# Counts z in fp16, turned by one fp16 product, and the permutation of spilled rows behind the sums of the second chunk

## The chip, the core and the metric

The kernel runs on one core of one Trainium2 chip. The metric is the device time of one execution in microseconds (us). Engines are named TensorE (PE; its weight loads are PEld), VectorE (DVE), ScalarE (ACT), GpSimd (POOL) and SyncE (SP).

## What is computed

A graph layer with a normalisation in front. Each of 6250 nodes has 64 features; each of 200000 edges has a source, a destination (the edges are sorted by destination) and one of 16 relations.

```
h = jnp.maximum(_layernorm(x, axis=-1), 0.0)
h_src = feat[src]
for r in range(num_rels):
    mask = etypes == r
    msg = msg + h_src * mask[:, None].astype(feat.dtype) @ weight[r]
out = jax.ops.segment_sum(msg, dst, num_segments=feat.shape[0])
x = x + out
```

## The kernel before

In a prologue the kernel normalises x, splits h into three bf16 parts (tile parts) and writes a table of h times every weight to DRAM, which fetched edges read later.

Most edges (144 groups of 896) take the sorted way. Two groups form one step n, 72 steps in all, and a step has three chunks c = 0, 1, 2 of its 17 source ranges. For a step the kernel

- compares and ranks its edges by source range (sort_ranges, sort_slots, sort_values on VectorE, sort_ranks on TensorE),
- permutes them into slots by one-hot products (sort_permute, L1250); ScalarE copies the result to z_sb (take_z, L649): z holds for each slot a row within the source range (part 0) and a key of relation and target (part 1),
- turns part 0 by a transpose (sort_turn, L1285); ScalarE copies it to rel_row (L655), SyncE writes it to DRAM and reads it back to all partitions (write_rel, spread_rel), and VectorE compares it with the node ids: source hots (L996),
- compares part 1 with an iota, one column of z_sb as the scalar of each compare: key hots (key_hots, L1007),
- gathers the source rows by products of parts and source hots (gather, L1334); ScalarE copies them to bf16 messages (L708),
- sums them by key by products of messages and key hots (sum_sorted, L1352), one chunk behind the gather; ScalarE copies the sums out (L725) and every second step they are weighed with the relations' weights (weigh, L1376).

The sorting of step n + 2 and n + 3 runs beside the gathers and sums of step n. Everything of the sorting on TensorE shares the PSUM bank ps[6], so the order of its writers and readers is kept by semaphores: s_zev counts the copies of z, s_xzev the copies of spilled rows, s_rread the reads of ranks.

Edges that find no slot are spilled. Every two steps (w = n // 2; call this a double step) VectorE makes hots for them (sort_spilled, L869, spill_hot), TensorE permutes them (permute_spilled, L1279), ScalarE copies the result (spill_z, L669), VectorE makes a table row and a window of it (spilled_rows, L908 to L914), GpSimd fetches those rows (fetch_spilled, L558), and weigh uses them.

The edges left (93 sums of six tiles) are fetched from the table by GpSimd's indirect DMAs (L571), 555 of them, and summed by TensorE (sum_gathered, L1390) in steps that a planner sets. TensorE gives GpSimd one sign (s_go) for each call at places that the planner picks. All 591 calls wait on these signs in the order of one queue.

The order on TensorE is a written one: in each chunk gather, then sort_permute (c = 1), rank_spilled and sort_turn (c = 2), then the sums of the chunk before, then permute_spilled, sum_gathered, sort_ranks (c = 2) and weigh (c = 1). ScalarE and VectorE follow written orders of their own; SyncE's and GpSimd's queues are in order too.

Of the kernel before, what the change touches and what calls it, by code (L numbers as in the profile page):

```python
# [8 lines left out]
F16 = mybir.dt.float16  # L9
BF16 = mybir.dt.bfloat16  # L10
I32 = mybir.dt.int32
ALU = mybir.AluOpType
ACT = mybir.ActivationFunctionType
AX = mybir.AxisListType.X
P = 128
# [14 lines left out]
def gnn_program(nc, x, src, dst, etype, weight, out):  # L30
# [11 lines left out]
    NS, SJ, TP, SQ, SK, SW, GR = 144, 8, 112, 17, 3, 17, 4  # L42

    WINS = 4
    CAP, HJ = P // WINS, 2 * SJ // WINS
    XC = P // 2
    NPR, PT = NS // 2, 2 * SJ
# [54 lines left out]

    def spill_placed(n, c):

        return n // 2 if c == 0 and n % 2 == 0 else None

    def banks_of(n, c):
        return range(*CHUNKS[c])
# [126 lines left out]
    with ctx:  # L235
# [28 lines left out]
        win_x = sb("win_x", [P, 2, TARGETS])  # L264
        iota_own = sb("iota_own", [P, TARGETS])
        spreadv = sb("spreadv", [P, PT, 2, SQ], F16)
        z_sb = sb("z_sb", [P, 3, 2, SQ])
        rel_row = sb("rel_row", [SQ, 2, P], F16)
        iota_key = sb("iota_key", [P, R * SW], F16)
        iota_slot = sb("iota_slot", [P, P], F16)  # L270
# [227 lines left out]
        def _(pool):  # L498
# [4 lines left out]
            pool.memset(ones[:, :], 1.0).then_inc(s_const, 1)  # L503
            pool.memset(tri[:, :], 1.0).then_inc(s_const, 1)
            pool.memset(tri_own[:, :], 1.0).then_inc(s_const, 1)
            pool.wait_ge(s_const, 3)
            pool.affine_select(out=tri_own[:, :], in_=tri_own[:, :], compare_op=ALU.is_ge, fill=0.0, base=0,
                               pattern=[[1, P]], channel_multiplier=-1).then_inc(s_const, 1)
            pool.affine_select(out=tri[:, :], in_=tri[:, :], compare_op=ALU.is_gt, fill=0.0, base=0,
# [4 lines left out]
                pool.iota(tile[:, :], pattern, base=base, channel_multiplier=per,  # L514
                          allow_small_or_imprecise_dtypes=True).then_inc(s_const, 1)

            pool.wait_ge(s_const, 10)
            pool.memset(vals[96:P, :, :, :], -1.0).then_inc(s_const, 1)
            pool.wait_ge(s_const, 11)
            for a in range(WINS):  # L520
                own = slice(a % 2 * HJ, a % 2 * HJ + HJ)
                pool.memset(vals[:, a // 2::2, own, 4:5], float(a * SW)).then_inc(s_const, 1)
            pool.wait_ge(s_const, 15)
            for c in (2, 3):
                a, b = LN[c]
                pool.wait_ge(s_cent, c + 1)
# [74 lines left out]
        def _(act):  # L601
# [12 lines left out]
            def take_turned(n):  # L614

                which, a, b = n // 2, n % 2 * HJ, (HJ, SJ)[n % 2]
                if n == 0:
                    act.wait_ge(s_const, 11)
                act.wait_ge(s_turn_s, n + 1)
                seen = ps[6 + n % 2][0:TP, 0:(b - a) * NSA].rearrange("p (j s) -> p s j", s=NSA)  # L620
                to = vals[0:TP, 0:NSA, a:b, (0, 1, 3)[which]]
                act.copy(to, seen).then_inc(s_turned_s, 1)
# [130 lines left out]
        def _(dve):  # L753
# [99 lines left out]

            def sort_ranges(g):
                if g == 0:
                    dve.wait_ge(s_const, 15)
                    dve.wait_ge(s_turned_s, 2)
                else:
                    dve.wait_ge(s_vals, g)
                    dve.wait_ge(s_ranked, g)  # L860
                qids = vals[:, 2 * g:2 * g + 2, :, 0:1].rearrange("p s j v -> p (s j) v").to_broadcast([P, PT, SQ])
                dve.tensor_tensor(ranges[:, :, :], qids, repeat(iota_range[:, :], PT), ALU.is_equal).then_inc(s_ranges, 1)
# [40 lines left out]
            def spilled_rows(w):  # L903

                b = w % 2
                dve.wait_ge(s_xzev, w + 1)
                z = spill_z[:, b, :].rearrange("p (o v) -> p o v", o=1).to_broadcast([P, 2, 5 * 2])
                step(dve.tensor_tensor(spill_terms[:, :, :], z, spill_coef[:, :, :], ALU.mult))  # L908
                if w >= 2:
                    dve.wait_ge(s_gx[b], 16 * (w // 2))  # L910
                    dve.wait_ge(s_fl, w - 1)
                step(dve.tensor_reduce(spill_sum[:, :], spill_terms[:, :, :], AX, ALU.add))
                dve.tensor_copy(spill_row[:, b:b + 1], spill_sum[:, 0:1])
                step(dve.tensor_scalar(win_x[:, b, :], iota_own[:, :], spill_sum[:, 1:2], -1.0, ALU.subtract, ALU.is_equal))  # L914
                dve.nop(nofuse=True).then_inc(s_xwin, 1)
# [154 lines left out]
            for n in range(NPR):  # L1070
                ahead, sorting = n + 1 < NPR, n + 2 < NPR
                adds = add_sums(n - 2) if n >= 2 else iter(())
                if sorting:
                    sort_slots(n + 2)
                    sort_values(n + 2)
                    next(adds, None)
                    if n + 3 < NPR:
                        sort_ranges(n + 3)
                        next(adds, None)
                if ahead:  # L1080
                    for k in range(SK):
                        source_hots(n + 1, k)
                        next(adds, None)
                    key_hots(n + 1, 0)
                    next(adds, None)
                if n % 2 == 0:
                    spilled_rows(n // 2)
                if ahead:
                    key_hots(n + 1, 1)
                    next(adds, None)  # L1090
                for m in sums_in[n + 1] if ahead else ():
                    gathered_hots(m)
                    next(adds, None)
                if ahead:
                    key_hots(n + 1, 2)
                for _ in adds:
                    pass
                last_supers(n)
                if n % 2 == 1 and sorting:
                    sort_spilled((n + 1) // 2)  # L1100
                if n == NPR - 3:

                    step(dve.tensor_reduce(excess[:, 2:3], spill_rank[:, :, :, :].rearrange("p w c o -> p (w c o)"), AX, ALU.max))
                    step(dve.tensor_scalar(excess[:, 2:3], excess[:, 2:3], float(-XC), None, ALU.add))
                    dve.tensor_reduce(excess_max[:, :], excess[:, :], AX, ALU.max).then_inc(s_excess, 1)
                if n == NPR - 2:
                    dve.wait_ge(s_excessT, 1)
                    step(dve.tensor_reduce(flag[:, :], ps[6][0:1, 0:P], AX, ALU.max))
                    dve.tensor_scalar(flag_int[:, :], flag[:, :], 0.0, None, ALU.max).then_inc(s_flag, 1)
# [53 lines left out]
        def _(pe):  # L1163
# [58 lines left out]
            def sort_ranks(g):  # L1222
                if g - 3 in TURNS_AT:
                    pe.wait_ge(s_turned_b, TURNS_AT.index(g - 3) + 1)
                if g == 0:
                    pe.wait_ge(s_turned_s, 6)
                    pe.wait_ge(s_const, 15)
                pe.wait_ge(s_ranges, g + 1)
                if g >= 1:
                    pe.wait_ge(s_relrow, g)  # L1230
                if g >= 2 and g % 2 == 0:
                    pe.wait_ge(s_scopy, g // 2)
                pe.matmul(ps[6][:, 0:PT * SQ], tri[:, :], ranges[:, :, :].rearrange("p c q -> p (c q)"), start=True, stop=False)
                to = ps[6][:, 0:PT * SQ].rearrange("p (s j q) -> p s j q", s=WINS, j=HJ)
                of = ranges[:, :, :].rearrange("p (s j) q -> p s j q", j=HJ)
                for j in range(HJ - 1):
                    n = HJ - 1 - j
                    earlier = of[:, :, j:j + 1, :].to_broadcast([P, WINS, n, SQ])
                    last = pe.matmul(to[:, :, j + 1:, :], ones[:, :], earlier, start=False, stop=j == HJ - 2)  # L1239
                last.then_inc(s_ranked, 1)  # L1240

            def sort_permute(g):
                pe.wait_ge(s_slots, g + 1)
                pe.wait_ge(s_vals, g + 1)
                if g >= 2 and g % 2 == 0:
                    pe.wait_ge(s_xzev, g // 2)
                values = spreadv[:, :, :, :].rearrange("p (a j) v q -> p a j (v q)", j=HJ)
                slots = slot_hot[:, :, :].rearrange("p (j a) z -> p j (a z)", j=HJ)
                for j in range(HJ):
                    last = pe.matmul(ps[6][:, 0:WINS * 2 * SQ].rearrange("p (a c) -> p a c", a=WINS), slots[:, j, :],  # L1250
                                     values[:, :, j, :], start=j == 0, stop=j == HJ - 1)
                last.then_inc(s_z, 1)
# [18 lines left out]

            def permute_spilled(w):
                pe.wait_ge(s_shot, w + 1)
                pe.wait_ge(s_rread, min(2 * w + 3, NPR))
                if w >= 1:
                    pe.wait_ge(s_xzev, w)
                slots = spill_hot[:, :, :].rearrange("p (j a) z -> p j (a z)", j=PT)
                for j in range(PT):
                    last = pe.matmul(ps[6][:, 480:480 + 5 * 2].rearrange("p (a v) -> p a v", a=2), slots[:, j, :],  # L1279
                                     vals[:, GR * w + j // SJ:GR * w + GR:2, j % SJ, :], start=j == 0, stop=j == PT - 1)  # L1280
                last.then_inc(s_xz, 1)

            def sort_turn(g):
                pe.wait_ge(s_zev, WINS * (g + 1))
                pe.transpose(ps[6][0:SQ, 0:P], z_sb[:, g % 3, 0, :], ident[:, :]).then_inc(s_relT, 1)  # L1285

            piece(0)
            for i in range(PAIRS + 1):
# [182 lines left out]
```

## Time and profile before

| what | us |
|---|---|
| median of 3 runs | 935.9 (933.46 to 937.21) |
| the profiled execution, its own time | 934.32 |
| its span, first to last instruction | 932.6 |
| TensorE busy | 853.6 |
| VectorE busy | 814.3 |
| GpSimd busy | 648.0 |
| ScalarE busy | 500.1 |

The profile is of one execution, at a mean granted TensorE clock of 0.978. An engine's busy time is the union of its instructions; the idle time in front of an instruction is put down to what ended it, and "issue" is idle time that ends with nothing that the profile shows. The steps run from about 99 us on; before lies the prologue, behind 919 us the output.

### The profile page before, as it was taken

The page shows a single profiled execution, that of the slowest core. Times are in us where ns is not written, and L with a number is a line of the kernel's source. Part 1 is how long each engine was busy: PE and PEld are TensorE (multiplying, and loading weights), DVE is VectorE, ACT ScalarE, POOL GpSimd, SP SyncE. Part 2 cuts the span into 40 slices and gives each one's busy share as a digit, 9 for nine tenths or more (in the row PEclk, how much of TensorE's full clock was granted, in tenths as well). Part 3 has the DMA queues.
Part 4 walks back from the last instruction along what each step waited for, and adds up shares of the span by engine and source line. Part 5 has one row for each costly group of instructions (what it writes and reads, how often), then busy time and mean ns, then how long its engine had stood idle before and what let it go on. Part 6 is the DMA issues. An engine that isn't in the chain of part 4 may idle for free.

```text
span 932.6 us, 53664 instructions
## 1 busy us (share of the span) xinstructions
PE 853.6 (92%) x22645; PEld 717.8 (77%) x22645; DVE 814.3 (87%) x2834; ACT 500.1 (54%) x1510; POOL 648.0 (69%) x626
## 2 busy tenths in 40 slices
PE   4879899889999989999989989999999999899995
PEld 1334788778888878888878878888888888788785
DVE  6587899999988999899997997998998998799884
ACT  3688655455555545555555555555555555355451
POOL 4150377777777777777777777777777777777760
PEclk9889999999999999999999999999999999899998
DMA  8769533223223222222322222223222332233212
GB/s 249 306 263 360 200 77 81 73 75 92 77 74 94 77 77 76 76 79 76 76 76 77 76 77 77 77 76 77 77 77 76 86 90 78 53 94 83 76 50 70
DMA packets 42491, 95.11 MB, mean 102 GB/s; under 512 B 15316, under 2 KB 15318, under 8 KB 42250
## 3 DMA queue, kind: packets, MB, share of 16 engines
q1 hardware_dynamic: 22428, 70.10, 21.6%
q0 software_dynamic: 18912, 19.40, 11.2%
q8 instruction: 180, 2.95, 1.3%
q10 hardware_dynamic: 910, 2.16, 0.8%
q14 instruction: 61, 0.50, 0.2%
HBM read 64.01 MB, written 27.60 MB: 98 GB/s over the span
## 4 chain that ended last, share of the span: by engine, by line
PE 54%; DVE 20%; issue 10%; DMA 10%; ACT 3%; POOL 2%; DVEq 1%; SPq 0%; ACTq 0%
PE ps L1334 19%; PE ps L1352 16%; DVE u L1007 7%; PE ps L1376 7%; DMA u<-rel_dram 5%; PE ps L1390 3%; DVE u L996 3%; PE ps L1191 2%; DMA rel_dram<-rel_row 2%; DMA u<-table,row_idx 2%; POOL u L571 2%; PE ps L1250 2%; PE ps L1279 2%; DVE spill_hot L869 1%; ACT u L640 1%
## 5 line engine op out<-in xcount | busy, mean ns | idle before, releaser
L571 POOL DMA_INDIRECT u<-table,row_idx x555 | 581.5, 1048 | 202.7 <-issue 132.3
L708 ACT CAST u<-ps 128x384 bf16<-128x384 f32 (+1 forms) x648 | 284.0, 477 | 314.2 <-PE ps L1334 310.2
L1334 PE MATMUL ps<-parts,u 128*128 128x192 bf16 x3528 | 328.8, 247 | 0.6 <-ACT key_p L630 0.6
L1334 PEld LDWEIGHTS ps<-parts,u 128*128 128x128 bf16 x3528 | 282.6, 98 | 14.3 <-issue 10.1
L1352 PE MATMUL ps<-u 32*64 32x272 bf16 (+1 forms) x14976 | 271.9, 276 | 5.1 <-issue 4.5
L1007 DVE TENSOR_SCALAR u<-iota_key,z_sb 128x272 bf16<-128x272 f16 x1224 | 268.5, 288 | 8.5 <-DVE win_x L914 7.4
L1352 PEld LDWEIGHTS ps<-u 32*64 32x64 bf16 x14976 | 210.4, 104 | 45.9 <-issue 26.8
L996 DVE TENSOR_SCALAR u<-u,node_id 128x2048 bf16<-128x2048 f16 (+1 forms) x216 | 159.8, 768 | 36.2 <-DMA u<-rel_dram 34.8
L725 ACT COPY u<-ps 128x272 f32<-128x272 f32 (+3 forms) x288 | 96.7, 422 | 53.7 <-PE ps L1352 53.0
L1376 PE MATMUL ps<-u,w_cat 128*64 128x136 f32 x1152 | 86.5, 289 | 3.1 <-ACT u L725 1.4
L1376 PEld LDWEIGHTS ps<-u,w_cat 128*64 128x64 f32 x1152 | 74.3, 140 | 3.9 <-issue 2.3
L1024 DVE TENSOR_TENSOR accT<-accT,u 128x17 f32 (+1 forms) x373 | 62.4, 167 | 8.6 <-ACT u L725 4.7
L1191 PE MATMUL ps<-w_cat,hT 64*128 64x512 f32 x196 | 61.9, 712 | 5.8 <-ACT u L640 5.6
L1390 PEld LDWEIGHTS ps<-u 128*64 128x64 f32 x1110 | 40.2, 139 | 28.1 <-issue 27.3
L1390 PE MATMUL ps<-u 128*64 128x32 f32 x1110 | 49.0, 227 | 13.1 <-DMA u<-table,row_idx 11.7
L649 ACT COPY z_sb<-ps 32x34 f32<-32x34 f32 x288 | 52.1, 181 | 10.8 <-PE ps L1250 5.0
L640 ACT COPY u<-ps 128x512 f32<-128x512 f32 x98 | 51.3, 609 | 12.2 <-PE ps L1191 9.2
L924 DVE TENSOR_TENSOR spreadv<-ranges,vals 128x544 f16<-128x544 f16 x72 | 51.5, 716 | 0.0
L875 DVE TENSOR_TENSOR ranks<-ps,ranges 128x272 f32<-128x272 f32 x72 | 31.0, 430 | 20.0 <-PE ps L1239 19.9
L869 DVE TENSOR_TENSOR spill_hot<-iota_slot,spill_rank 128x2048 f16<-128x2048 f16 x36 | 45.3, 1257 | 1.2
L558 POOL DMA_INDIRECT msg_x<-table,spill_row x36 | 37.8, 1050 | 11.0 <-issue 7.0
L1191 PEld LDWEIGHTS ps<-w_cat,hT 64*128 64x128 f32 x196 | 25.8, 213 | 22.6 <-ACT u L640 11.4
(138 smaller groups left out, 655.6 us busy)
## 6 DMA issues: line engine op xcount, KB each, us to landing
u<-rel_dram SPq DMA_DIRECT2D x72, 544.0 KB
table<-u SPq DMA_DIRECT2D x24, 1024.0 KB, 4.9
u<-table,row_idx POOLq DMA_INDIRECT x555
rel_dram<-rel_row SPq DMA_DIRECT2D x72, 4.2 KB
out<-h_sb SPq DMA_DIRECT2D x3, 224.0 KB
out<-h_sb ACTq DMA_DIRECT2D x3, 224.0 KB
msg_x<-table,spill_row POOLq DMA_INDIRECT x36
w_cat<-weight SPq DMA_DIRECT2D x2, 256.0 KB, 4.7
```

The costliest lines, as they stand in the source:

```text
L571: pool.indirect_dma_start(out=msg_p[:, b, j, :], out_offset=None, in_=table, in_offset=bass.IndirectOffsetOnAxis(ap=row_idx[:, j, m:m + 1] ...
L640: act.copy(t_out[:, i % TRING, t, half * BANK:(half + 1) * BANK], ps[piece_bank(k)][:, :]).then_inc(s_tev, 1)
L708: act.copy(msg_s[:, u % MB, 0:width, :].rearrange("p q c -> p (q c)"), ps[gather_bank(u)][:, 0:width * ROW]).then_inc(s_gev, 1)
L725: act.copy(agg[:, n % 2 * WINS + a, 0:width], ps[AGG[a]][:, 0:width]).then_inc(s_aev, 1)
L996: last = dve.tensor_scalar(hot[:, n % HRING, k, 0:there * P], bc[:, n % BCR, 0:there * P], node_id[:, k:k + 1], None, ALU.is_equal)
L1007: last = dve.tensor_scalar(khot[:, part % KR, i, :], iota_key[:, :], z_sb[:, n % 3, 1, q:q + 1], None, ALU.is_equal)
L1024: dve.tensor_tensor(here, here, of, ALU.add).then_inc(s_add, 1)
L1191: last = pe.matmul(bank[:, :], hT[t * D:(t + 1) * D, i % 2, :], w_cat[t * D:(t + 1) * D, half * R // 2:(half + 1) * R // 2, :].rearrange(" ...
L1334: last = pe.matmul(there, hot[:, n % HRING, t - q * SK, q * P:(q + 1) * P], parts[:, t, :], start=t == blocks[0], stop=t == blocks[-1])
L1352: last = pe.matmul(ps[AGG[a]][half * D:(half + 1) * D, keys], msg_s[rows, u % MB, q % 2, part * D:(part + 1) * D], khot[rows, chunk % KR, ...
L1376: last = pe.matmul(ps[AGG[0]][half * D:(half + 1) * D, KEYS:TWIDE], w_cat[:, r, :], agg[:, :, r * SW:(r + 1) * SW], start=first, stop=r >= ...
L1390: last = pe.matmul(ps[AGG[1]][half * D:(half + 1) * D, sum_place(m)], msg_p[rows, m % PRING, j, :], hot_p[rows, m % PHOTS, j, :], start=Fa ...
```

## The change

The tile z_sb becomes fp16 (ScalarE's copies convert), and the turn becomes an ordinary product with an fp16 identity, which GpSimd makes in the prologue. permute_spilled moves from chunk 0 to chunk 1 of the even step, behind the sums there, and gets a wait for the copies of z; the wait on s_xzev moves from sort_permute to sort_turn of the even steps. ScalarE's copy of spill_z and VectorE's spilled_rows move along.

```
     def spill_placed(n, c):
-        return n // 2 if c == 0 and n % 2 == 0 else None
+        return n // 2 if c == 1 and n % 2 == 0 else None
...
-        z_sb = sb("z_sb", [P, 3, 2, SQ])
+        z_sb = sb("z_sb", [P, 3, 2, SQ], F16)
+        ident_half = sb("ident_half", [P, P], F16)
...
+            pool.memset(ident_half[:, :], 0.0).then_inc(s_const, 1)
+            pool.wait_ge(s_const, 4)
+            pool.affine_select(out=ident_half[:, :], in_=ident_half[:, :], compare_op=ALU.not_equal, fill=1.0, base=0,
+                               pattern=[[-1, P]], channel_multiplier=1).then_inc(s_const, 1)
...
-                if n % 2 == 0:
-                    spilled_rows(n // 2)
                 if ahead:
                     key_hots(n + 1, 1)
                     next(adds, None)
                 for m in sums_in[n + 1] if ahead else ():
                     gathered_hots(m)
                     next(adds, None)
+                if n % 2 == 0:
+                    spilled_rows(n // 2)
...
             def sort_permute(g):
...
-                if g >= 2 and g % 2 == 0:
-                    pe.wait_ge(s_xzev, g // 2)
+                if g >= 4 and g % 2 == 0:
+                    pe.wait_ge(s_xzev, g // 2 - 1)
...
             def permute_spilled(w):
                 pe.wait_ge(s_shot, w + 1)
+                pe.wait_ge(s_zev, WINS * min(2 * w + 3, NPR))
...
             def sort_turn(g):
                 pe.wait_ge(s_zev, WINS * (g + 1))
-                pe.transpose(ps[6][0:SQ, 0:P], z_sb[:, g % 3, 0, :], ident[:, :]).then_inc(s_relT, 1)
+                if g >= 2 and g % 2 == 0:
+                    pe.wait_ge(s_xzev, g // 2)
+                pe.matmul(ps[6][0:SQ, 0:P], z_sb[:, g % 3, 0, :], ident_half[:, :], start=True, stop=True).then_inc(s_relT, 1)
```

On TensorE, in chunks 0 and 1 of an even step (the end of the sums of the step before, gather, permutation, sums, gathered rows, weighing), the rows were, before:

```order
L1352 MATMUL ps<-u 64x272 x56
L1352 MATMUL ps<-u 64x136 x8
L1279 MATMUL ps<-vals,spill_hot 128x10 x16
L1334 MATMUL ps<-parts,u 128x192 x18
L1250 MATMUL ps<-spreadv,u 128x136 x4
L1352 MATMUL ps<-u 64x272 x72
L1390 MATMUL ps<-u 64x32 x6
L1376 MATMUL ps<-u,w_cat 64x136 x8
```

and with the change, where the lines have moved by 4 to 7:

```order
L1359 MATMUL ps<-u 64x272 x56
L1359 MATMUL ps<-u 64x136 x8
L1341 MATMUL ps<-parts,u 128x192 x18
L1254 MATMUL ps<-spreadv,u 128x136 x4
L1359 MATMUL ps<-u 64x272 x72
L1284 MATMUL ps<-vals,spill_hot 128x10 x16
L1397 MATMUL ps<-u 64x32 x6
L1383 MATMUL ps<-u,w_cat 64x136 x8
```

The sixteen products of spill_hot (L1279, now L1284) have moved from in front of the gather to behind the sums, ahead of the gathered rows and the weighing.

On ScalarE, in the same stretch (sums, spill_z, messages, z, messages of the third chunk), the rows with their waits were, before:

```order
L725 COPY u<-ps 128x272 [waits s_agg]
L725 COPY u<-ps 128x272 x3
L669 COPY spill_z<-ps 128x10 [waits s_xz]
L708 CAST u<-ps 128x384 [waits s_agg,s_gat] x3
L649 COPY z_sb<-ps 32x34 [waits s_relT,s_khot,s_z]
L649 COPY z_sb<-ps 32x34 x3
L708 CAST u<-ps 128x384 [waits s_agg,s_gat] x2
```

and with the change:

```order
L729 COPY u<-ps 128x272 [waits s_agg]
L729 COPY u<-ps 128x272 x3
L712 CAST u<-ps 128x384 [waits s_agg,s_gat] x3
L653 CAST z_sb<-ps 32x34 [waits s_relT,s_khot,s_z]
L653 CAST z_sb<-ps 32x34 x3
L673 COPY spill_z<-ps 128x10 [waits s_xz]
L712 CAST u<-ps 128x384 [waits s_agg,s_gat] x2
```

spill_z now stands behind the copies of z, and these have become casts.

## Rows read from the trace of the kernel before

**Rows 1.** Groups by line, GpSimd, 130 to 880 us: busy us, mean ns | idle before.

```profile
L571 POOL DMA_INDIRECT u<-table,row_idx x523 | 547.9, 1048 | 159.4 <-issue 123.8 <-PE ps L1334 20.4 <-PE ps L1352 11.6
L558 POOL DMA_INDIRECT msg_x<-table,spill_row x33 | 34.1, 1033 | 10.1 <-issue 6.4 <-PE ps L1334 3.0 <-PE ps L1352 0.6
```

**Rows 2.** List of waits, whole span: us in total, times, longest us.

```profile
POOL u L571 <- issue: 132.3, 434, 0.3
...
PE ps L1390 <- DMA u<-table,row_idx: 11.7, 7, 3.6
PE ps L1279 <- DVE spill_hot L869: 10.5, 12, 1.9
```

**Rows 3.** TensorE in order of time, five places: start, us, what, [idle before].

```profile
488.72 0.68 PE L1390 MATMUL ps<-u 128*64 128x32 f32 x12 [3.58 <-DMA u<-table,row_idx]
...
558.15 0.86 PE L1390 MATMUL ps<-u 128*64 128x32 f32 x12 [2.78 <-DMA u<-table,row_idx]
...
796.93 0.86 PE L1390 MATMUL ps<-u 128*64 128x32 f32 x12 [2.74 <-DMA u<-table,row_idx]
...
865.50 0.54 PE L1390 MATMUL ps<-u 128*64 128x32 f32 x12 [1.58 <-DMA u<-table,row_idx]
...
875.81 0.64 PE L1390 MATMUL ps<-u 128*64 128x32 f32 x11 [0.63 <-DMA u<-table,row_idx]
```

**Rows 4.** All engines in order of time, step 34, 480 to 485 us.

```profile
480.99 0.55 PE L1279 MATMUL ps<-vals,spill_hot 128*128 128x10 f16 x16 [0.61 <-DVE spill_hot L869]
...
482.24 0.71 DVE L924 TENSOR_TENSOR spreadv<-ranges,vals 128x544 f16<-128x544 f16 x1
...
483.06 0.40 PE L1250 MATMUL ps<-spreadv,u 128*128 128x136 f16 x4
...
483.49 0.79 ACT L649 COPY z_sb<-ps 32x34 f32<-32x34 f32 x4
...
484.60 0.54 PE L1390 MATMUL ps<-u 128*64 128x32 f32 x12
```

**Rows 5.** TensorE and ScalarE in order of time, step 28, 415 to 420 us.

```profile
415.66 0.56 PE L1279 MATMUL ps<-vals,spill_hot 128*128 128x10 f16 x16
416.08 1.65 PE L1334 MATMUL ps<-parts,u 128*128 128x192 bf16 x18
417.56 0.40 PE L1250 MATMUL ps<-spreadv,u 128*128 128x136 f16 x4
417.89 1.25 PE L1352 MATMUL ps<-u 32*64 32x272 bf16 x72
419.07 0.89 PE L1390 MATMUL ps<-u 128*64 128x32 f32 x24
...
417.19 0.21 ACT L669 COPY spill_z<-ps 128x10 f32<-128x10 f32 x1
417.25 1.30 ACT L708 CAST u<-ps 128x384 bf16<-128x384 f32 x3
418.36 0.82 ACT L649 COPY z_sb<-ps 32x34 f32<-32x34 f32 x4
```

**Rows 6.** TensorE in order of time, prologue, 76 to 77 us.

```profile
76.31 0.28 PE L1285 MATMUL ps<-ident,z_sb 128*17 128x128 f32 x1
76.43 0.27 PE L1185 MATMUL ps<-ident,h_sb 128*128 128x128 f32 x1
```

**Rows 7.** Groups by line and shape, VectorE, whole span.

```profile
L1007 DVE TENSOR_SCALAR u<-iota_key,z_sb 128x272 bf16<-128x272 f16 x1224 | 268.5, 288 | 8.5 <-DVE win_x L914 7.4 <-PE ps L1352 0.8
...
L862 DVE TENSOR_TENSOR ranges<-vals,iota_range 128x272 f16<-128x272 f16 x72 | 31.9, 443 | 0.2
```

**Rows 8.** TensorE and ScalarE in order of time, step 70, 893 to 898 us.

```profile
894.13 0.56 PE L1279 MATMUL ps<-vals,spill_hot 128*128 128x10 f16 x16 [1.10 <-DVE spill_hot L869]
...
897.40 0.54 PE L1390 MATMUL ps<-u 128*64 128x32 f32 x12
...
893.09 1.28 ACT L725 COPY u<-ps 128x272 f32<-128x272 f32 x4 [0.57 <-PE ps L1352]
```

More of the change, by code:

```diff
@@ L505, in _ @@
             pool.memset(tri_own[:, :], 1.0).then_inc(s_const, 1)
-            pool.wait_ge(s_const, 3)
+            pool.memset(ident_half[:, :], 0.0).then_inc(s_const, 1)
+            pool.wait_ge(s_const, 4)
+            pool.affine_select(out=ident_half[:, :], in_=ident_half[:, :], compare_op=ALU.not_equal, fill=1.0, base=0,
+                               pattern=[[-1, P]], channel_multiplier=1).then_inc(s_const, 1)
             pool.affine_select(out=tri_own[:, :], in_=tri_own[:, :], compare_op=ALU.is_ge, fill=0.0, base=0,
@@ L515, in _ @@
                           allow_small_or_imprecise_dtypes=True).then_inc(s_const, 1)
-            pool.wait_ge(s_const, 10)
+            pool.wait_ge(s_const, 12)
             pool.memset(vals[96:P, :, :, :], -1.0).then_inc(s_const, 1)
-            pool.wait_ge(s_const, 11)
+            pool.wait_ge(s_const, 13)
             for a in range(WINS):
@@ L522, in _ @@
                 pool.memset(vals[:, a // 2::2, own, 4:5], float(a * SW)).then_inc(s_const, 1)
-            pool.wait_ge(s_const, 15)
+            pool.wait_ge(s_const, 17)
             for c in (2, 3):
@@ L617, in take_turned @@
                 if n == 0:
-                    act.wait_ge(s_const, 11)
+                    act.wait_ge(s_const, 13)
                 act.wait_ge(s_turn_s, n + 1)
@@ L855, in sort_ranges @@
                 if g == 0:
-                    dve.wait_ge(s_const, 15)
+                    dve.wait_ge(s_const, 17)
                     dve.wait_ge(s_turned_s, 2)
@@ L1226, in sort_ranks @@
                     pe.wait_ge(s_turned_s, 6)
-                    pe.wait_ge(s_const, 15)
+                    pe.wait_ge(s_const, 17)
                 pe.wait_ge(s_ranges, g + 1)
```

## The prediction

> **What bounds the kernel now.** I read the groups by line for the one queue that never rests, then the list of waits, then TensorE's timeline at its waits on that queue, and last the places where the edit lands.
>
> GpSimd issues 591 indirect gathers (555 of table rows, 36 of spilled rows). In the stretch from 130 to 880 us its two groups are busy 547.9 + 34.1 us and idle 159.4 + 10.1 us [rows 1]. That is 751.5 us, the whole stretch. The idle time is no wait: in the list it is 434 pauses that sum to 132.3 us, none longer than 0.3 us [rows 2], a fixed pause behind each call. So the queue runs back to back, call behind call. What the reader is to see: TensorE's signs (s_go) do not pace this queue; each call finds its sign already given, and a faster TensorE cannot make it end sooner.
>
> TensorE feels the queue in seven waits of L1390 (the sums of gathered rows), 11.7 us in all [rows 2]. Five of them are in [rows 3]: 3.58 us at 488.7, 2.78 at 558.2, 2.74 at 796.9, 1.58 at 865.5 and 0.63 at 875.8; the other two, 0.4 us together, lie before 796.9. At each, TensorE has caught up with the queue, and everything ahead of it is forgiven. The end is then the time at which the queue lets go at 875.8 us, plus what TensorE and VectorE do from there. Two numbers decide the case: how much later TensorE gets in each double step (steps 2w and 2w+1, one permutation of spilled rows), set against those 11.7 us, and what changes behind 875.8 us.
>
> **The change part by part.** *The permutation moves (P, L1279).* In a double step where VectorE is late [rows 4], P waits 0.61 us for spill_hot and starts at 480.99; the gather follows, and L1250 starts at 483.06, 0.11 us behind the end of spreadv (482.24 + 0.71 = 482.95). So two things end together there: P with its gather, and VectorE's way from spill_hot to spreadv. Taking P away in front does not free L1250, since VectorE's order up to spreadv is unchanged; the 10.5 us in 12 waits for spill_hot [rows 2] turn into waits for spreadv, one for one. P's own time, which lay beside VectorE's, now stands behind the sums of the step's first chunk: L1390 at 484.60 comes about 0.42 us later (P's time, 415.66 to 416.08 in [rows 5]). The new wait on s_zev costs nothing there: z is out at 483.49 + 0.79 = 484.28, before 484.60.
>
> In a double step that TensorE leads [rows 5], P fills 415.66 to 416.08 with no wait. Without it the gather and L1250 move up, but ScalarE does not: its copies of z end at 418.36 + 0.82 = 419.18, held by its own row of copies (the sums, then three messages from 417.25), which starts when the previous sums end, P or no P. Spill_z (417.19) no longer stands ahead of the messages, which gives back 0.06 us. P then waits for z until about 419.12, ends at 419.53, and L1390, now at 419.07, starts 0.46 us later. Queued behind the waiting P on TensorE are L1390, the weighing, the third gather and the turn; the turn feeds the row that VectorE needs for its next source hots, so VectorE gets later with it, not earlier. Mean of the two kinds: 0.44 us.
>
> *The turn in fp16 (L1285).* In the prologue the fp32 turn starts at 76.31 and the next product at 76.43: it occupies 0.12 us [rows 6]. The nearest fp16 product, L1250, takes (417.89 - 417.56) / 4 = 0.083 us [rows 5]. Saving 0.04 us a turn, 0.08 in a double step; the bounds are nothing and the whole 0.12. A rule would make this larger. The Trainium skill, "FP8 and Floating Point Precision", TensorE Precision Notes, says that true fp32 takes four passes through the array; by it the saving would be three passes of 0.083 us, 0.25 us a turn and 18 us over 72 turns. The row disagrees, since the turn occupies 0.12 us in all; I go by the row; while the queue holds, neither reaches the end.
>
> *z in fp16.* ScalarE's four copies (0.82 us [rows 5]) become casts, as its messages beside them are already; same shape, no change. VectorE's 1224 key compares (288 ns each, 268.5 us [rows 7]) read their per-partition value from z as two bytes. No row has such an operand. Below, a gain does not reach the end, as VectorE is not what holds 875.8 us. Above, the nearest slower row of the same width, L862, takes 443 ns [rows 7]: 0.155 us in each of 1224, 190 us. I take zero, because only one value per partition changes and the streams do not. By the Trainium skill, "DVE: scalar operands, raw-bit mode, write accounting and state across instructions", Scalar operands, a bf16 scalar costs what an fp32 one does; by it this term is zero too.
>
> *The rest.* spilled_rows moves about one chunk of key hots later on VectorE and finds spill_z long done; its result is needed only for the fetch of the spilled rows, a call in GpSimd's queue, which runs behind its signs. GpSimd's two new prologue instructions lie ahead of its wait for VectorE's normalisation. The gathers, their order and the steps that use them are the same.
>
> *The sum.* A double step costs 0.44 - 0.08 = 0.36 us more. From 415.66 to 480.99 [rows 4, 5] are three, 21.8 us each, so the waits of [rows 3] stand 17 (from the first double step on), 3, 10.5, 3 and 0.5 double steps apart. Lateness against the queue: 17 x 0.36 = 6.1, less 3.6, leaves 2.5; 3 more add 1.1, less 2.8, leaves 0.8; 10.5 add 3.8, less 2.7 and the 0.4, leaves 1.5; 3 add 1.1, less 1.6, leaves 1.0; the last half adds 0.2, less 0.6, leaves 0.6 us at 875.8.
>
> Behind 875.8 one P is left that gains. In step 70 there is no L1250, so the wait of 1.10 us for spill_hot ahead of 894.13 [rows 8] has nothing to turn into. The gather can start at 893.0 and the sums behind it move up with it (the copies that free their banks end at 893.09 + 1.28 = 894.37); only the order of P and the sums changes, so L1390, now at 897.40, comes up to 1.1 us sooner. Sum: 0.6 - 1.1 = -0.5 us. The profiled execution took 934.3 us (span 932.6 plus 1.7 around it), so 933.8; the median of the runs shown, 935.9, is 1.6 above it, so **935.4 us**.
>
> **The rivals.**
> A, *the queue holds* (above). For it: no pause over 0.3 us. In its favour also that any gain of TensorE before 875.8 is lost in longer waits of L1390. Between full turn savings (0.44 - 0.24 = 0.2 us a double step) and none (0.46), the lateness at 875.8 is 0 to 34 x 0.46 - 11.7 = 3.9 us: -1.1 to +2.8 us, 934.8 to 938.7.
>
> B, *slower: P and its wait for z are exposed in every double step and outrun the 11.7 us.* One mechanism, at P behind the first chunk's sums. It decides from 0.5% (4.7 us, about what a measurement of this kernel can tell from no change): (4.7 + 1.1 + 11.7) / 34 = 0.51 us a double step. At 0.55 it gives 18.7 - 11.7 - 1.1 = +5.9, 941.8. For it: my 0.46 is close, and a later turn makes VectorE late again. Against it: half of the double steps show z out in time.
>
> C, *faster: the queue gives way.* If its pauses did hide TensorE's signs, or its calls got shorter, the 10.5 us of waits and up to 72 x 0.12 = 8.6 us of turns would count: 935.9 - 19.1 = 916.8 at most. Or the calls shorten: 1% of 547.9 + 34.1 us [rows 1] is 5.8 us, 929.6. Against it: 434 equal pauses, and the work beside the calls is the same.
>
> D, *the change does not do what it says: the two-byte operand slows the key compares.* At the upper bound above, less what VectorE can hide, it is at most 935.9 + 190 = 1126. Against it: nothing in the streams changes.
>
> **How the numbers follow.** A 0.72, B 0.17, C 0.09, D 0.02. The range takes A's bounds, most of B and the near part of C: 930.5 to 942. Faster by over 0.5% (below 931.2) is C, 0.09; slower by over 0.5% (above 940.6) is B and D, 0.19; within it 0.72.
>
> **What would show it.** L1390's waits on the gathers shrink from 11.7 us to some 3 to 5 us, while GpSimd still has no pause over 0.3 us: right. The waits on spill_hot go and those of L1250 on spreadv grow by as much; P waits on z_sb in TensorE-led double steps for 0.3 to 0.5 us; the key compares stay at 288 ns; L1390 of step 70 comes about 1.1 us sooner against the end. If GpSimd shows longer pauses or shorter calls, A is wrong; if L1390 waits no more at all, B; if the key compares leave 288 ns, D.

## The result, and the profile after

The changed kernel takes 939.99 us (median of 22 runs, 937.42 to 944.21) against 935.86 us for the kernel before (22 runs, 931.8 to 940.76). The ratio is 1.0045, 95% interval 1.0031 to 1.0059: 4.2 us slower, where no change was forecast. The profiled execution took 941.69 us, its span is 940.0 us.

Groups by line, GpSimd, 130 to 880 us, of the changed kernel (busy us, mean ns | idle before); they answer to [rows 1]:

```profile
L575 POOL DMA_INDIRECT u<-table,row_idx x519 | 547.8, 1055 | 158.2 <-issue 121.3 <-PE ps L1341 18.3 <-PE ps L1359 11.3
L562 POOL DMA_INDIRECT msg_x<-table,spill_row x33 | 34.9, 1057 | 10.1 <-issue 7.9 <-PE ps L1341 1.8 <-PE ps L1359 0.3
```

The queue of gathers still runs call behind call: 547.8 + 34.9 + 158.2 + 10.1 = 751 us, the whole stretch (its very last call stands under "What stays open"). The list of waits of the changed kernel (us in total, times, longest us) answers to [rows 2]:

```profile
POOL u L575 <- issue: 130.4, 428, 0.3
...
DVE u L1000 <- DMA u<-rel_dram: 45.5, 32, 5.4
...
PE ps L1254 <- issue: 25.7, 24, 2.6
...
PEld ps L1254 <- DVE u L873: 23.3, 15, 2.8
...
PE ps L1254 <- DVE spreadv L928: 6.1, 5, 1.8
...
PE ps L1284 <- issue: 3.7, 8, 1.0
...
PE ps L1397 <- DMA u<-table,row_idx: 1.1, 1, 1.1
...
PE ps L1284 <- ACT z_sb L653: 0.3, 1, 0.3
```

Two things have moved. TensorE's waits on the gathers (L1397, before L1390) are all but gone, 1.1 us where [rows 2] had 11.7. Its waits ahead of the permutation into slots (L1254) are 25.7 + 6.1 us; "issue" names no releaser, but the weight load of the same line waits for VectorE's slots of L873. So TensorE no longer runs into the queue; it runs into VectorE: it waits 29 times ahead of L1254 (24 + 5), where the two permutations of the kernel before waited 20 times for VectorE (12 for spill_hot [rows 2], 8 for spreadv). How the two sums compare is read from the groups by line and shape, TensorE, 130 to 880 us. The kernel before:

```profile
L1390 PE MATMUL ps<-u 128*64 128x32 f32 x1056 | 46.4, 227 | 13.1 <-DMA u<-table,row_idx 11.7 <-issue 1.4
L1250 PE MATMUL ps<-spreadv,u 128*128 128x136 f16 x264 | 26.4, 221 | 7.3 <-DVE spreadv L924 6.8
...
L1279 PE MATMUL ps<-vals,spill_hot 128*128 128x10 f16 x528 | 18.2, 169 | 10.9 <-DVE spill_hot L869 8.7 <-issue 1.6 <-DVE ranks L875 0.7
```

The changed kernel, the same stretch:

```profile
L1397 PE MATMUL ps<-u 128*64 128x32 f32 x1044 | 44.7, 227 | 3.3 <-issue 2.0 <-DMA u<-table,row_idx 1.1
L1254 PE MATMUL ps<-spreadv,u 128*128 128x136 f16 x260 | 26.1, 221 | 29.8 <-issue 24.6 <-DVE spreadv L928 4.9
...
L1284 PE MATMUL ps<-vals,spill_hot 128*128 128x10 f16 x512 | 18.1, 169 | 3.2 <-issue 3.0 <-ACT z_sb L653 0.3
```

Ahead of the two permutations TensorE idles 29.8 + 3.2 = 33.0 us where it idled 7.3 + 10.9 = 18.2: 14.8 us more. Ahead of the gathered rows it idles 3.3 instead of 13.1: 9.8 us less. The difference, 5.0 us, is near the loss of 4.2 us; the spans of these two executions differ by 7.4 us.

Step 28 of the changed kernel, TensorE and then ScalarE in order of time (start, us), answers to [rows 5]:

```profile
425.47 0.40 PE L1254 MATMUL ps<-spreadv,u 128*128 128x136 f16 x4
425.80 1.25 PE L1359 MATMUL ps<-u 32*64 32x272 bf16 x72
427.44 0.55 PE L1284 MATMUL ps<-vals,spill_hot 128*128 128x10 f16 x16 [0.39 <-issue]
427.92 0.89 PE L1397 MATMUL ps<-u 128*64 128x32 f32 x24
...
425.42 1.29 ACT L712 CAST u<-ps 128x384 bf16<-128x384 f32 x3
426.53 0.81 ACT L653 CAST z_sb<-ps 32x34 f16<-32x34 f32 x4
```

The copies of z end at 426.53 + 0.81 = 427.34; P waits 0.39 us for them, and occupies 0.48 us (427.44 to 427.92) where it occupied 0.42. From the permutation into slots to the gathered rows it is 2.45 us, where [rows 5] have 1.51. Where VectorE is late, step 32, TensorE of the changed kernel shows the other side:

```profile
449.87 0.40 PE L1254 MATMUL ps<-spreadv,u 128*128 128x136 f16 x4 [2.62 <-issue]
450.19 1.29 PE L1359 MATMUL ps<-u 32*64 32x272 bf16 x72
451.42 0.56 PE L1284 MATMUL ps<-vals,spill_hot 128*128 128x10 f16 x16
451.91 0.31 PE L1397 MATMUL ps<-u 128*64 128x32 f32 x4
```

Here P has no wait at all, but its 0.49 us (451.42 to 451.91) follow a wait of 2.62 us in which it could have been done. That wait is the shadow that the move has left behind.

### The profile page after: what moved, and what is told of

Read it like the earlier page. It is cut to its first block, busy times and chain, and to the rows that moved or that the text cites. A ratio compares the mean times of both kernels' runs of the same rounds, so it can differ in the third digit from the quotient of the medians.

```text
span 940.0 us, 53737 instructions
## 1 busy us (share of the span) xinstructions
PE 855.4 (91%) x22645; PEld 720.7 (77%) x22645; DVE 816.3 (87%) x2834; ACT 499.0 (53%) x1510; POOL 653.4 (70%) x628
## 4 chain that ended last, share of the span: by engine, by line
PE 70%; DVE 15%; issue 7%; DMA 3%; ACT 3%; DVEq 0%; POOL 0%; SPq 0%; ACTq 0%
PE ps L1341 26%; PE ps L1359 23%; PE ps L1383 7%; DVE u L1011 5%; PE ps L1397 4%; PE ps L1254 2%; PE ps L1195 2%; PE ps L1284 2%; DVE u L1000 2%; DMA table<-u 1%; PE ps L1237 1%; ACT u L644 1%; DMA u<-rel_dram 1%; PE ps L1243 1%; ACT vals L626 1%
## 5 line engine op out<-in xcount | busy, mean ns | idle before, releaser
L575 POOL DMA_INDIRECT u<-table,row_idx x555 | 586.5, 1057 | 203.2 <-issue 130.4
L1341 PEld LDWEIGHTS ps<-parts,u 128*128 128x128 bf16 x3528 | 282.7, 98 | 18.5 <-issue 11.7
L1000 DVE TENSOR_SCALAR u<-u,node_id 128x2048 bf16<-128x2048 f16 (+1 forms) x216 | 159.7, 768 | 48.6 <-DMA u<-rel_dram 45.5
L1383 PE MATMUL ps<-u,w_cat 128*64 128x136 f32 x1152 | 84.1, 285 | 1.4 <-ACT u L729 1.4
L1383 PEld LDWEIGHTS ps<-u,w_cat 128*64 128x64 f32 x1152 | 72.4, 138 | 1.7 <-ACT u L729 1.7
L653 ACT CAST z_sb<-ps 32x34 f16<-32x34 f32 x288 | 52.1, 181 | 21.4 <-PE ps L1254 15.8
L1254 PE MATMUL ps<-spreadv,u 128*128 128x136 f16 x288 | 28.9, 221 | 32.1 <-issue 25.7
L1397 PE MATMUL ps<-u 128*64 128x32 f32 x1110 | 47.9, 227 | 3.3 <-issue 2.0
L1254 PEld LDWEIGHTS ps<-spreadv,u 128*128 128x128 f16 x288 | 19.5, 96 | 40.4 <-DVE u L873 23.3
L1397 PEld LDWEIGHTS ps<-u 128*64 128x64 f32 x1110 | 39.4, 139 | 11.3 <-issue 9.5
L562 POOL DMA_INDIRECT msg_x<-table,spill_row x36 | 37.8, 1050 | 12.9 <-issue 10.8
L873 DVE TENSOR_TENSOR spill_hot<-iota_slot,spill_rank 128x2048 f16<-128x2048 f16 x36 | 45.3, 1258 | 1.2
```

The source lines that it names most:

```text
L575: pool.indirect_dma_start(out=msg_p[:, b, j, :], out_offset=None, in_=table, in_offset=bass.IndirectOffsetOnAxis(ap=row_idx[:, j, m:m + 1] ...
L1000: last = dve.tensor_scalar(hot[:, n % HRING, k, 0:there * P], bc[:, n % BCR, 0:there * P], node_id[:, k:k + 1], None, ALU.is_equal)
L1341: last = pe.matmul(there, hot[:, n % HRING, t - q * SK, q * P:(q + 1) * P], parts[:, t, :], start=t == blocks[0], stop=t == blocks[-1])
L1383: last = pe.matmul(ps[AGG[0]][half * D:(half + 1) * D, KEYS:TWIDE], w_cat[:, r, :], agg[:, :, r * SW:(r + 1) * SW], start=first, stop=r >= ...
L1397: last = pe.matmul(ps[AGG[1]][half * D:(half + 1) * D, sum_place(m)], msg_p[rows, m % PRING, j, :], hot_p[rows, m % PHOTS, j, :], start=Fa ...
```

## The experiments

Sixteen further runs were made; two of them repeat the kernel before and the changed kernel. Ratios are to the kernel before, run beside each; differences are turned into us with 935.9 us. "Light" kernels leave 92 of GpSimd's 591 calls out, so that the queue holds nothing: TensorE has no wait on the gathers in their lists, and GpSimd now waits up to 3.4 us for a sign (kernel before) where no pause was over 0.3. What else the missing calls may change was not tried apart.

| kernel | all gathers | light queue |
|---|---|---|
| before | 1.0003 (0.9981 to 1.0024) | 0.9823 (0.9792 to 0.9855) |
| fp16 z and turn alone | 1.0010 (0.9986 to 1.0034) | 0.9815 (0.9789 to 0.9841) |
| move alone | 1.0033 (1.0014 to 1.0053) | 1.0005 (0.9982 to 1.0029) |
| changed | 1.0045 (1.0031 to 1.0059) | 0.9973 (0.9945 to 1.0000) |
| changed, one product in P | 1.0023 (1.0006 to 1.0040) | 0.9795 (0.9763 to 0.9826) |
| changed, P behind the weighing | 1.0056 (1.0030 to 1.0082) | 0.9902 (0.9878 to 0.9926) |
| before, P twice | not run | 0.9854 (0.9828 to 0.9880) |

**The two halves of the change.** First the kernel before once more (no edit), then each half: the first edit below with the fp16 turn, and the second with the waits and spilled_rows that go with it. Of each edit only the main lines are shown, cut at "...".

> The kernel before, once more, for a second profile of it. All theories: ratio 1.000. It tells how much of the difference of the two profiles is chance: whether GpSimd's gathers again average 1048 ns and whether TensorE again waits some 12 us for them in all, each long wait followed by a stretch at half clock.

Measured: 935.99 us, ratio 1.0003. Its waits on the gathers are 10.1 us in 5, so the 11.7 us in 7 of [rows 2] belong to one execution.

```
-        z_sb = sb("z_sb", [P, 3, 2, SQ])
+        z_sb = sb("z_sb", [P, 3, 2, SQ], F16)
...
-        return n // 2 if c == 0 and n % 2 == 0 else None
+        return n // 2 if c == 1 and n % 2 == 0 else None
```

> z in fp16 and the fp16 turn alone, the permutation of spilled rows left in chunk 0. Theory 1 (the moved permutation is what costs): 0 to 3 us faster than before, ratio 0.997 to 1.000, since the turn gives 0.04 us and the queue of gathers takes most of it. Theory 2 (fp16 z slows VectorE's key compares or, through them, GpSimd's calls): as slow as the changed kernel, 1.003 to 1.006, with calls at 1055 ns or more.

> The permutation of spilled rows and spilled_rows moved as in the change, z in fp32 with its transpose. Theory 1: as slow as the changed kernel or 1 to 3 us slower still, ratio 1.004 to 1.008, with the waits on the queue of gathers under 3 us and those of the permutation into slots over 28 us. Theory 2: ratio 1.000.

Measured: fp16 alone 936.88 us, ratio 1.0010 (no difference that can be told), move alone 938.89 us, ratio 1.0033. The move is what costs; what the fp16 half does is too small to tell, some 2 us either way. In the move alone TensorE waits 2.7 us on the gathers and 24.5 + 6.4 us ahead of the permutation into slots, as expected, while the ratio came out just below the 1.004 to 1.008 expected.

**P's own products or its waits.**

```
-                for j in range(PT):
+                for j in range(1):
...
```

> The changed kernel with one product in place of sixteen in the permutation of spilled rows (the rows of the other fifteen are left out), at its new place with all its waits. Theory 1a (its own 0.42 us, which now stands on the way from the permutation into slots to the turn): back to before, ratio 0.998 to 1.001. Theory 1b (its wait for the copies of z and the later copies of spilled rows): stays at 1.003 to 1.005.

Measured: 937.23 us, ratio 1.0023, between the two theories, with TensorE's waits on the gathers back at 9.8 us in 6. With the queue in the way this did not decide; the light kernels below do better.

**The queue made light.** The sign is taken, the call is not made:

```
                     wait_for_sign()
+                    if j == PJ - 1 and m < NP - 1:
+                        continue
                     pool.indirect_dma_start(
                         out=msg_p[:, b, j, :], ...
...
```

> The kernel before with one of six gathers of each sum left out of GpSimd's queue (92 of 591 calls; TensorE's products read the fifth tile's rows twice instead, so its work, its signs and their places are the same; the sums of gathered rows are not those of the reference). Theory 1 (the queue holds TensorE up at the waits, and covers lateness): 10 to 18 us faster than before, the 11.7 us of waits and the half-clock stretches behind the three long ones, ratio 0.981 to 0.990. Theory 2 (the queue is not what bounds): ratio 0.997 to 1.000.

> The same gathers left out, z in fp16 and the fp16 turn alone. Theory 1: 0 to 3 us faster than the kernel before with the gathers left out, ratio to before 0.979 to 0.990. If the turn saves 0.25 us, as four passes of fp32 would make it, up to 18 us faster than that kernel.

> The same gathers left out, the permutation of spilled rows moved, z in fp32. Theory 1 (0.45 to 0.5 us a double step, with nothing that covers it): 15 to 17 us slower than the kernel before with the gathers left out. Theory 3 (what the move costs is that GpSimd's calls get longer, 9 ns each): within 3 us of it.

> The same gathers left out of the changed kernel. Theory 1: 12 to 17 us slower than the kernel before with the gathers left out, so within 4 us of the changed kernel with all gathers, whose end the queue no longer sets. Theory 3: within 3 us of the kernel before with the gathers left out.

Measured: 918.66, 916.61, 932.68 and 932.46 us. The kernel before gains 16.6 us: that much the queue costs it; the changed kernel gains 6.7. Between the light kernels the whole change costs 0.9973 - 0.9823 = 0.0150, 14.0 us (give or take 3.9), 0.41 us a double step in the mean; the move alone 17.0 us; the fp16 half -0.7 us, give or take 3.9, far from 18. Theory 3 falls, since the price is there although this queue waits for signs. The same groups by line and shape, 130 to 880 us, of the light kernel before:

```profile
L1252 PE MATMUL ps<-spreadv,u 128*128 128x136 f16 x268 | 26.9, 221 | 6.2 <-DVE spreadv L926 5.4 <-issue 0.2
L1281 PE MATMUL ps<-vals,spill_hot 128*128 128x10 f16 x528 | 18.3, 168 | 12.9 <-DVE spill_hot L871 10.8 <-issue 2.0
```

and of the light changed kernel:

```profile
L1256 PE MATMUL ps<-spreadv,u 128*128 128x136 f16 x264 | 26.5, 221 | 30.4 <-issue 24.9 <-DVE spreadv L930 5.4
L1286 PE MATMUL ps<-vals,spill_hot 128*128 128x10 f16 x528 | 18.6, 169 | 2.3 <-issue 1.2 <-ACT z_sb L655 0.8
```

Idle ahead of the two permutations: 19.1 us before, 32.7 us after, 13.6 more, beside 14.0 us measured (the spans of these two executions differ by 11.1). The move's price is this idle time. Which later work makes VectorE late is less clear. With all gathers its waits for the relation row (L996, now L1000) grow from 34.8 us to 45.5, and those for the products that rank the edges (`ranks`) fall from 19.9 to 14.9. With the light queue it is the other way: the relation row 39.8 to 41.2, the ranks 7.8 to 15.4. The turn that feeds the relation row and the ranks both stand behind P on TensorE.

**What of the move costs**, with the light queue. One product in P as above; P behind the weighing; and the sixteen products made twice at the old place:

```
                     sum_sorted(*STREAM[i - 1])
-                if spill_placed(n, c) is not None:
-                    permute_spilled(spill_placed(n, c))
...
                     weigh(weighed_in(n))
+                if spill_placed(n, c) is not None:
+                    permute_spilled(spill_placed(n, c))
...
-                for j in range(PT):
+                for j in (*range(PT), *range(PT)):
```

> The changed kernel with one of six gathers of each sum left out and one product in place of sixteen in the permutation of spilled rows. Theory 1a (its own time, now between the permutation into slots and the turn, is the price): 10 to 14 us faster than the changed kernel with the light queue (932.5), so 918 to 922 us. Theory 1b (its waits, or the later copies and sums of spilled rows on ScalarE and VectorE, are the price): 928 to 932 us.

> The changed kernel with the same gathers left out, and the permutation of spilled rows one place later still, behind the sums of gathered rows and the weighing of chunk 1, where the copies of z are long done. Theory 1a: no better, 930 to 934 us, since it still stands between the permutation into slots and the turn. Theory 1b: the wait for z gone, 3 us or more faster, 925 to 930 us.

> The kernel before with the same gathers left out, and the sixteen products of the permutation of spilled rows made twice at the old place, ahead of the gather of chunk 0. Theory 1a (the old place lies partly in VectorE's shadow): 0.4 us more in each of 36, half of it covered by the later waits for spreadv: 5 to 9 us slower than the kernel before with the light queue (918.7), 924 to 928 us. If the old place has no shadow: 15 us, 933 us; if it is all shadow: 918 to 920 us.

Measured: 915.82, 926.82 and 923.08 us. Without fifteen of its sixteen products the light changed kernel is 16.7 us faster, past the far end of what theory 1a expected: P's own time at this place is the price. At the old place the same time once more costs 2.9 us, give or take 3.9, of some 14, less than the 5 to 9 that theory 1a expected: there P is at most half exposed. One product at the old place was not run. The light kernel with P twice:

```profile
L1281 PE MATMUL ps<-vals,spill_hot 128*128 128x10 f16 x1056 | 31.7, 168 | 13.6 <-DVE spill_hot L871 12.2 <-issue 1.1 <-DVE ranks L877 0.3
L1252 PE MATMUL ps<-spreadv,u 128*128 128x136 f16 x268 | 27.3, 224 | 5.4 <-DVE spreadv L926 5.4
```

The products take 31.7 us instead of 18.3, and the waits for spill_hot and spreadv stay as they were (19.0 us in all, 19.1 with P once). So these rows do not show where the other 13.4 us went; that they lie in VectorE's shadow is argued from the small price, not seen.

Against expectation, P behind the weighing is 6.6 us better than behind the sums. Its rows:

```profile
L1256 PE MATMUL ps<-spreadv,u 128*128 128x136 f16 x268 | 26.7, 221 | 26.9 <-issue 20.9 <-DVE spreadv L930 5.8
L1286 PE MATMUL ps<-vals,spill_hot 128*128 128x10 f16 x528 | 18.5, 169 | 0.0
```

P waits for nothing there, where it waited 2.3 us behind the sums, and the wait ahead of L1256 is 26.9 us, 3.5 less. So of the 14 us some 6 (give or take 3.4) are the place behind the sums, and 0.9902 - 0.9823 = 7.4 us stay, at a place that is still between the permutation into slots and the turn. Theories 1a and 1b each hold a part; which of the things that the place delays makes the 6 us was not tried apart.

**The same place with all gathers.** The edit above in the changed kernel:

> The changed kernel with all gathers and the permutation of spilled rows behind the weighing of chunk 1 instead of behind the sums. Theory 1 (the changed kernel is held by TensorE's order, the kernel before by the queue, and the better of the two orders falls back onto the queue): 2 to 4 us faster than the changed kernel, ratio to before 0.999 to 1.002, with TensorE's waits on the gathers back at 4 us or more. Theory 4 (the queue holds both): 1.003 to 1.005.

Measured: 941.3 us, ratio 1.0056. The order that is 6.6 us better with the light queue wins nothing with the whole one; TensorE's waits on the gathers are back, as theory 1 expected, but the time is not:

```profile
PE ps L1397 <- DMA u<-table,row_idx: 9.7, 6, 2.4
DVE spill_terms L912 <- ACT spill_z L673: 9.0, 5, 3.3
```

The second row says where at least part of the gain went: at this place P stands behind the gathered rows, so TensorE's waits for the queue delay it, and VectorE then waits for its result. TensorE's waits of 2.36, 2.42 and 1.67 us (ending at 560.80, 630.48 and 700.71) are each followed, 3 to 5 us on, by a wait of VectorE for spill_z of 3.29, 3.24 and 1.27 us (ending at 565.49, 634.95 and 704.07). With the light queue the same wait of VectorE is 1.1 us in all.

**Later sums**, an attempt to beat both kernels:

```
-    FIRST, LAST, LANDED, LEAST = 0.0, now - 20.0, 5.0, 1.0
+    FIRST, LAST, LANDED, LEAST = 0.0, now - 20.0, 12.0, 1.0
```

> The kernel before, with the sums of gathered rows placed some 7 us later in the steps (LANDED 12 in place of 5; signs, calls and the whole computation are the same). Theory 1 (TensorE's waits on the queue in mid-kernel, and the half-clock stretches behind them, are what the queue costs, and only its end bounds the rest): no wait over 1 us on the queue before 860 us, 2 to 6 us faster than before, ratio 0.993 to 0.998. Theory 4 (the queue's end alone sets the time): ratio 0.999 to 1.001, the waits of mid-kernel moved to the last sums.

> The same later placing with z in fp16 and the fp16 turn, the permutation of spilled rows left in chunk 0. Theory 1: as the kernel before with later sums or up to 2 us faster, ratio 0.992 to 0.998. Theory 4: 0.999 to 1.002.

> The same later placing in the changed kernel. Theory 1 (what the queue still costs it, 6.7 us, is meetings with the queue in mid-kernel and the half clock behind them): 3 to 7 us faster than the changed kernel, 933 to 937 us, ratio to before 0.997 to 1.001. Theory 4 (the longer calls of the changed kernel put the queue's end 5 us later, and that end sets the time): stays at 1.003 to 1.005.

> The changed kernel once more, for a second profile. All theories: ratio 1.003 to 1.006. If GpSimd's calls are longer because of the move and not by chance, they average 1053 ns or more again; by chance, 1044 to 1052. TensorE waits 1 to 5 us on the queue in all.

Measured: 936.86, 938.64 and 938.52 us, ratios 1.0031 (1.0005 to 1.0058), 1.0037 (1.0009 to 1.0065) and 1.0050 (1.0023 to 1.0077); the changed kernel again 937.8 us, 1.0048 (1.0025 to 1.0071). Theory 1 as written here fell: in the kernel before, L1390's waits shrink to 0.6 us, and nothing is won. Its 1.0031 fits neither theory. The list of waits of the kernel before with later sums says where the queue went:

```profile
PE ps L1279 <- DVE spill_hot L869: 17.7, 18, 1.9
PE ps L1376 <- issue: 15.0, 12, 3.0
```

The weighing (L1376) now waits 15.0 us. Its longest, in order of time, GpSimd's call and TensorE:

```profile
873.28 1.22 POOL L558 DMA_INDIRECT msg_x<-table,spill_row  x1 [0.30 <-issue]
...
876.53 0.65 PE L1376 MATMUL ps<-u,w_cat 128*64 128x136 f32 x3 [2.98 <-issue]
```

It begins 2.0 us behind the end of the call that fetches the spilled rows it needs (874.50), and those calls stand in the same queue. "issue" names no releaser; that it is this call is inferred from the program, where the weighing waits for that fetch. So with the sums moved out of its way, the same queue seems to hold TensorE at the weighing.

No kernel that computes everything beat the kernel before.

## Why the prediction was wrong

**The queue runs back to back:** right up to its last call: 428 pauses in the list of waits, none over 0.3 us. Ahead of the last call of all it pauses, as is shown under "What stays open"; a longer pause was the sign by which A was to be wrong.

**P's cost in a double step:** the mechanism right, two sizes off. P occupies 0.48 us at its new place, not 0.42, and its wait for z (0.39 in step 28) is there also in double steps that VectorE led before, as in step 34, where [rows 4] had z out in time:

```profile
494.93 1.25 PE L1359 MATMUL ps<-u 32*64 32x272 bf16 x72
496.57 0.55 PE L1284 MATMUL ps<-vals,spill_hot 128*128 128x10 f16 x16 [0.39 <-issue]
```

But such waits are few: 3.7 + 0.3 us in 9 of the 36 double steps, and 1.7 + 0.6 us in 4 in the second profile, where the prediction had them in half. In most double steps VectorE now is the late one, and P has no wait, as in step 32.

**The waits for spill_hot turn into waits for spreadv, one for one:** right in kind, wrong in size: 10.5 + 10.0 us became 31.8 us ahead of L1254. That VectorE gets later because the turn and the ranks do is argued, as said above. The prediction had it as lateness of 0.36 us a double step, 12.2 us less 1.1 in the tail, 11.1 us; the light pair measures 14.0, give or take 3.9.

**The turn:** wrong in sign. The prediction took 0.04 us a turn off, 0.08 in a double step. The turn itself did get shorter, but it starts later behind the row ahead of it, and that costs more. Step 29, TensorE, of the kernel before, and then of the changed one:

```profile
432.63 0.22 PE L1268 MATMUL ps<-spill_group,ones 128*128 128x24 f16 x3
432.70 0.27 PE L1285 MATMUL ps<-ident,z_sb 128*17 128x128 f32 x1
432.90 0.32 PE L1352 MATMUL ps<-u 32*64 32x272 bf16 x8
```

```profile
441.13 0.22 PE L1272 MATMUL ps<-spill_group,ones 128*128 128x24 f16 x3
441.28 0.22 PE L1292 MATMUL ps<-ident_half,z_sb 128*17 128x128 f16 x1
441.43 0.44 PE L1359 MATMUL ps<-u 32*64 32x272 bf16 x16
```

The turn itself takes 0.15 us instead of 0.20, but starts 0.15 instead of 0.07 us behind the row ahead of it. In steps without rank_spilled it is the same: in step 28, from the start of the gather ahead of the turn to the start of the sums behind it, 1.28 us (422.01 to 423.29) became 1.33 (430.85 to 432.18). Over 34 turns of each kind, from the start of the last product ahead to the start of the first behind, the means of 0.23 and 0.29 us became 0.25 and 0.33, so a double step loses some 0.07 us here instead of gaining 0.08. The difference, 0.15 us in each of 34, is 5 us of TensorE's time; how much of it reaches the end the runs of the fp16 half alone cannot tell (-0.7 us, give or take 3.9, with the light queue). The Trainium skill, "FP8 and Floating Point Precision", TensorE Precision Notes, with its four passes for true fp32, would have made the fp16 half worth some 18 us by an estimate; the light pair has 0.7 (give or take 3.9), so the measurement decides against it here.

**The key compares:** right, 286 ns against 288 [rows 7]:

```profile
L1011 DVE TENSOR_SCALAR u<-iota_key,z_sb 128x272 bf16<-128x272 f16 x1224 | 266.1, 286 | 8.1 <-PE ps L1359 4.1 <-DVE win_x L918 3.9
```

This agrees with the Trainium skill, "DVE: scalar operands, raw-bit mode, write accounting and state across instructions", Scalar operands: a bf16 scalar costs what an fp32 one does. Here the two-byte scalar is fp16.

**The tail:** hardly there. Step 70 of the changed kernel answers to [rows 8]:

```profile
903.66 0.41 PE L1284 MATMUL ps<-vals,spill_hot 128*128 128x10 f16 x10
904.82 0.31 PE L1284 MATMUL ps<-vals,spill_hot 128*128 128x10 f16 x6 [0.76 <-issue]
905.06 0.54 PE L1397 MATMUL ps<-u 128*64 128x32 f32 x12
```

From L1397 to the end it is 940.0 - 905.06 = 34.9 us, before 932.6 - 897.40 = 35.2: 0.3 us sooner, not 1.1, as P is held for 0.76 us in its middle.

**Lateness against the queue: this is the step that failed.** It let seven waits of one execution, 11.7 us, take up all but 0.6 of 12.2 us, and so came to -0.5 us where 4.2 were measured. The runs show a price of 14.0 us (give or take 3.9) where the sum had 11.1 with the tail, and a queue that takes up 9.8 of it (14.0 less the 4.2 us lost) where the sum had 11.6. The idle time ahead of L1397 agrees: 13.1 - 3.3 = 9.8 us less, and 11.9 - 1.1 = 10.8 less in the second profiles of both kernels. These are 2.9 and 1.8 us, in the same direction; against 11.7 us in hand there was no margin for that.

That the price is larger than 11.1 lies within its noise; two of its terms are seen to be too small, the turn (0.07 us more instead of 0.08 less) and P's own time (0.48 for 0.42). Nor did the lateness grow evenly: at step 34, ahead of the first long wait, where the sum had 6.1 us, L1254 starts 11.5 us later than L1250 of the kernel before (494.61 against 483.06), and 7.5 us later in the second profiles of both. Rival B's own path came true, TensorE's lateness outran the queue, and L1397 hardly waits (1.1 us, none in the second profile), which was B's sign. The mean of 0.41 us a double step is below the 0.51 from which B was said to decide: that bound was worked out from the same stock of waits.

**What stays open.** The light kernels say that TensorE's and VectorE's order would let the changed kernel end at 0.9973, and the queue lets the kernel before end at 1.000; yet with both in the way it takes 1.0045. Part of an answer stands at the queue's last call, which fetches spilled rows and needs its sign and VectorE's row numbers. The kernel before, the changed kernel, and the changed kernel's second profile:

```profile
903.29 1.00 POOL L558 DMA_INDIRECT msg_x<-table,spill_row  x1 [0.30 <-issue]
...
911.19 0.94 POOL L562 DMA_INDIRECT msg_x<-table,spill_row  x1 [2.27 <-issue]
...
907.34 0.94 POOL L562 DMA_INDIRECT msg_x<-table,spill_row  x1 [4.72 <-PE ps L1359]
```

In the changed kernel the queue waits here for the engines that it held up before. Longer calls are a rival: over the profiles with all gathers they average 1046 to 1057 ns, with and without the move, and 10 ns on 591 calls are 6 us. In the first profile of the changed kernel they have a part: 1057 ns against 1048, and the calls ahead of the last one end 5.9 us later. In the second profiles of both kernels they have none: 1047 ns against 1046, the calls ahead of the last end at 902.62 and 902.86 us, and the changed kernel's span is still 5.2 us longer (936.3 against 931.1). So the loss does not need them. Why the changed kernel is 6.7 us slower with the whole queue than with the light one, though it hardly waits for it, is not shown. One hint is VectorE's wait for the relation row that comes back through DRAM (L1000): 45.5 and 47.5 us in the two profiles with all gathers, 41.2 with the light queue; but for the kernel before it is 34.8 and 36.7 against 39.8, the other way.

## What to carry to other kernels

A piece of work that costs little where it stands, because its engine would wait there anyway, can cost its full time where it is put; look for the wait that it fills before moving it. Waits on another queue are cover only as far as that queue really is the bound: make the queue light once, and the price of an edit and the size of the cover can be read apart. Do not spend the sum of such waits from one profile to the last tenth.

## What the runs showed of the hardware

A long wait of TensorE can be paid for twice. Stretches of the kernel before around two of its waits in [rows 3] (us, busy us of PE, PEld, DVE, ACT, POOL, granted clock, DMA share, GB/s):

```profile
485.20:488.60 3.40, 0.00 (x0) 0.00 (x0) 3.11 (x16) 0.00 (x0) 2.58 (x3) 1.00 0.16 24
489.00:492.00 3.00, 3.00 (x35) 3.00 (x33) 1.98 (x12) 0.00 (x0) 2.39 (x3) 0.50 0.19 36
...
558.00:563.50 5.50, 5.35 (x50) 5.00 (x51) 3.02 (x16) 0.00 (x0) 4.28 (x5) 0.50 0.16 30
```

TensorE did nothing from 485.2 to 488.6 us, and behind that its granted clock is 0.50 (1.2 GHz of 2.4). At 558.78 sixteen products of the weighing take 2.09 us, where 1.13 is their time at full clock (428.64 in the changed kernel). The Trainium skill, "TensorE: Matmul & The Clock Gate", Part 1, describes a gate that halves the clock when the engine has not been busy; these rows agree. So the three long waits cost the kernel before more than their 9.1 us (the clock behind each is 0.50), and this may be part of why the light queue is worth 16.6 us and not 11.7. Not every wait is followed by it: behind the 2.62 us of step 32 in the changed kernel the granted clock is 1.00 (449.9 to 452.2).
